# Sliding-window attention inside a hybrid block: six pieces of a software-pipelined step change places

## The chip, the cores and the metric

One core of a Trainium2 chip runs the whole program. The time is the device time of one execution in microseconds; a kernel's figure is the median of its runs.

## The reference

The block adds four layers to a residual stream of 4096 tokens (4 sequences of 1024) by 128 features, in float32: a gated delta-rule attention with its gated MLP, a two-layer transformer ("ffn"), a sliding-window attention with 16 heads, and the two-layer transformer again with the same weights. The change lies in the transformer's attention, which therefore runs four times (two layers, two calls). Cut to that part:

```python
h = shift_token(x)                    # half the features from the token before
q, k, v = split(h @ wqkv, 3)          # 8 heads of 64
q = l2norm(q) * qs
k = l2norm(k) * ksc
q, k = rotary_xpos(q, k)
sim = einsum('bhwid,bhwjd->bhwij', q_blocks * 8, k_blocks_and_previous)   # blocks of 64
attn = softmax(where(mask, -max, sim))
x = x + (attn @ v_blocks_and_previous) @ wo
```

## The kernel before

Engines run their own instruction streams in program order, and semaphores ("marks") tie them together; every order is written out by hand. `local_attention` handles 32 tiles of 128 tokens per round, one tile per step of a loop over `i` (STEPS), with the stages of four tiles in flight: in step `i` the projections belong to tile u = i + 2, the transposes of q and k and the scores to tile i + 1, the transposes of the probabilities p and the product with v to tile i, and the output transposes and output projection to tile i - 1.

What each engine does in a step, with the lines of the profile:

- TensorE (called PE there): the q and k projections (L2019, into banks 0 and 1), the v projection (L2029, bank 6), the transposes of p for even heads (L2083, half 0), of q (L2050, bank 7), of k (L2057, bank 6), of p for odd heads (L2083, half 1), of the output o (L2109, bank 7), the scores (a mask matmul L2067, then L2075), once in four steps the transposes of the next input group (L2010), the output projection (L2115), and the product of probabilities and values (L2100), even heads and then odd heads.
- ScalarE (ACT): square of q (L2163), copy of v out of bank 6 (L2168), square of k (L2163), copies of q (L2174), k (L2180), p even (L2186) and o (L2192), the next input group (L2155), then the eight exponentials (L2200).
- VectorE (DVE): normalizes the output of tile i - 1 (L2289, L2291), multiplies q and k by the rotation tables (L2235, L2239), sums the squares (L2245) and clips them (L2247), copies p odd (L2270), takes the maxima of the scores (L2275), computes the exponent's shift nb (L2281) and adds the output to the residual (L2300).
- GpSimd (POOL): the inverse root rn of the norms, a power (L1985), after the clip; the rotation sum (L1988); the scaled k (L1992).
- SyncE issues the DMAs, among them two a tile that lay out v for the masked product.

Waits that matter here. The k transposes write bank 6, which v used, and wait for its copy (`v_sb`). The output transposes write bank 7, which q used, and wait for its copy (`qt_sb`). The scores wait for both copies before their first matmul:

```python
def scores(u):
    pe.wait_ge(*qt_sb.upto(u))
    pe.wait_ge(*kt_sb.upto(u))
```

The second half of the product with v writes bank 7 and waits for the residual addition of the tile before (`y_sb.need(pe, u - 1)`). The v projection waits for the normalization of an earlier tile (`o_sb`). The sum of squares on VectorE waits for both squares of ScalarE (`q_sq`).

Of the kernel before, what the change touches and what calls it, by code (L numbers as in the profile page):

```python
# [1840 lines left out]
def local_attention(counts, buffers, shared, ps, first, loaded, l, src, src_ready, dst, held, w, c):  # L1841
# [70 lines left out]
    def within(u):  # L1912
        return 0 <= u < TILES
# [108 lines left out]
    def project_v(pe, u):  # L2022
        o_sb.need(pe, u - AHEAD - 1, 1)
        pe.wait_ge(*ht_sb.upto(u // GT))
        if u < AHEAD:
            v_sb.need(pe, u - 1)
        kt_sb.need(pe, u - AHEAD)
        tokens = ht[:, u // GT % 2, u % GT * P:(u % GT + 1) * P]
        pe.matmul(ps[:, B6, :], tokens, wqkv[:, 2 * INNER:3 * INNER], start=True, stop=True).then_inc(v_ps.sem, 1)  # L2029
# [10 lines left out]
    def tensor(pe, before, after):  # L2040
        ready.need(pe, 0 if first else -1)

        def transpose_q(u):
            pe.wait_ge(*rot_sb.upto(u))
            if u == 0 and before is not None:
                before.result_read(pe)
            o_sb.need(pe, u - 2, 2)
            qt_sb.need(pe, u - 1)
            for i in range(PAIRS):
                mm = pe.transpose(ps[:, B7, i * P:(i + 1) * P], rot[:, u % 2, 2 * i:2 * i + 2, :], ident[:])  # L2050
            mm.then_inc(qt_ps.sem, 1)

        def transpose_k(u):
            pe.wait_ge(*ks_sb.upto(u))
            v_sb.need(pe, min(u + 1, TILES - 1))
            for i in range(PAIRS):
                mm = pe.transpose(ps[:, B6, i * P:(i + 1) * P], ks[:, u % 2, 2 * i:2 * i + 2, :], ident[:])  # L2057
            mm.then_inc(kt_ps.sem, 1)
# [4 lines that stand above are left out]
            pt_even.need(pe, u - 2)  # L2063
            pt_odd.need(pe, u - 2)
            seen = maskb[:, int(u % NT > 0), :].unsqueeze(1).to_broadcast([P, PAIRS, P])
            for half in range(2):
                pe.matmul(ps[:, score_bank(u, half), :], identb[:], seen, start=True, stop=False, skip_group_check=True)  # L2067
            s = u % RING
            for i in range(PAIRS):
                for half in range(2):  # L2070
                    rows = slice(64 * half, 64 * half + 64)
                    own_then_previous = kt[rows, i, 2 * s - 1:2 * s + 1, :][:, ::-1, :] if s else kt[rows, i, 0:2 * RING:2 * RING - 1, :]
                    both = kt[rows, i, 2 * s:2 * s + 2, :]
                    for blk, keys in ((0, own_then_previous), (1, both)):
                        mm = pe.matmul(ps[64 * blk:64 * blk + 64, score_bank(u, half), i * P:(i + 1) * P],  # L2075
                                       qt[rows, u % 2, i, 64 * blk:64 * blk + 64], keys,
                                       start=False, stop=True, skip_group_check=True)
            mm.then_inc(s_ps.sem, 1)

        def transpose_p(u, half):  # L2080
            exp_sb.need(pe, u, half + 1)
            for i in range(PAIRS):
                mm = pe.transpose(ps[:, score_bank(u, half), i * P:(i + 1) * P], pr[:, u % 2, half, i, :], ident[:])  # L2083
            mm.then_inc(pt_ps.sem, 1)

        def attend(u, half):
            if half == 0:
                pe.wait_ge(*pt_even.upto(u))
                v_low[u % RING].need(pe, u // RING)
                v_up[(u - 1) % RING].need(pe, (u - 1) // RING)  # L2090
                kt_sb.need(pe, min(u + 1, TILES - 1))
                if u % GT == 1:
                    ht_sb.need(pe, min(u // GT + 1, GROUPS - 1))
            else:
                pe.wait_ge(*pt_odd.upto(u))
                y_sb.need(pe, u - 1)
            for i in range(PAIRS):
                head = 2 * i + half
                for blk, values in ((0, vm), (1, v)):
                    mm = pe.matmul(ps[64 * blk:64 * blk + 64, (B6, B7)[half], i * (DH + 1):(i + 1) * (DH + 1)],  # L2100
                                   pt[:, u % 2, half, i, 64 * blk:64 * blk + 64], values[:, u % RING, head, :],
                                   start=True, stop=True)
            mm.then_inc(o_ps.sem, 1)

        def transpose_o(u):
            pe.wait_ge(*o_sb.upto(u))
            qt_sb.need(pe, min(u + 2, TILES - 1))
            for i in range(4):
                mm = pe.transpose(ps[:, B7, i * P:(i + 1) * P], o[:, u % 2, 2 * i:2 * i + 2, :], ident[:])  # L2109
            mm.then_inc(ot_ps.sem, 1)  # L2110

        def project_out(u):
            pe.wait_ge(*ot_sb.upto(u))
            for i in range(4):
                mm = pe.matmul(ps[:, B7, 0:D], ot[:, u % 2, i, :], wo[:, i, :], start=i == 0, stop=i == 3)  # L2115
            mm.then_inc(y_ps.sem, 1)

        for i in STEPS:
            u = i + AHEAD
            if i == TILES - 1:  # L2120
                turned.need(pe, TILES - 1)
                q_sq.need(pe, TILES - 1)
                after.tensor_turn(pe)
            if 0 < u < TILES:
                project_qk(pe, u)
                project_v(pe, u)
            if within(i):
                transpose_p(i, 0)
            if within(i + 1):
                transpose_q(i + 1)  # L2130
                transpose_k(i + 1)
            if within(i):
                transpose_p(i, 1)
            if within(i - 1):
                transpose_o(i - 1)
            if within(i + 1):
                scores(i + 1)
            if i % GT == 1 and i // GT + 1 < GROUPS:
                transpose_h(pe, i // GT + 1)
            if i == TILES - 1:  # L2140
                after.tensor_first(pe)
            if within(i - 1):
                project_out(i - 1)
            if within(i):
                attend(i, 0)
                attend(i, 1)
            if i == TILES - 1:
                after.tensor_second(pe)

    def scalar(act, after):  # L2150
# [6 lines left out]
        def square(u, r):  # L2157
            if r == 0:
                act.wait_ge(*qk_ps.upto(u))
                sums.need(act, u - 1, 1)  # L2160
            else:
                turned.need(act, u, 1)
            act.activation(sq[:, r].rearrange("p h i -> p (h i)"), ps[:, QK + r, :], ACT.Square).then_inc(q_sq.sem, 1)  # L2163
# [7 lines left out]
        def copy_qt(u):  # L2171
            act.wait_ge(*qt_ps.upto(u))
            s_ps.need(act, u - 2)
            act.activation(qt[:, u % 2], ps[:, B7, :].rearrange("p (i k) -> p i k", k=P), ACT.Copy).then_inc(qt_sb.sem, 1)  # L2174
# [30 lines left out]
        for i in STEPS:  # L2205
            u = i + AHEAD
            if within(u):
                square(u, 0)
                copy_v(u)
                square(u, 1)  # L2210
            if within(i + 1):
                copy_qt(i + 1)
            if within(i + 1):
                copy_kt(i + 1)
            if within(i):
                copy_pt(i)
            if within(i - 1):
                copy_ot(i - 1)
            if i % GT == 1 and i // GT + 1 < GROUPS:
                copy_ht(i // GT + 1)  # L2220
            if within(i + 1):
                softmax(i + 1)
            if i == TILES - 1:
                after.scalar_first(act)
# [41 lines left out]
    def vector(dve, after):  # L2266
# [35 lines left out]
        for i in STEPS:  # L2302
            u = i + AHEAD
            if within(i - 1):
                normalize(i - 1, 0)
                normalize(i - 1, 1)
            if i == TILES - 1:
                after.vector_turned(dve)
            if 0 < u < TILES:
                turn(dve, u, 1)  # L2310
                turn(dve, u, 0)
            if 0 < u < TILES:
                squared_norms(dve, u)
            if within(i):
                copy_pt(i)
            if within(i + 1):
                maximum(i + 1)
            if within(i - 1):
                add(i - 1)
            if i in (TILES - 6, TILES - 5):  # L2320
                after.vector_moments(dve, i - (TILES - 6))
            if i == TILES - 2:
                after.vector_norms(dve)
# [660 lines left out]
```

## Time and profile before

| | |
|---|---|
| median of 3 runs | 3542.41 us |
| their range | 3537.34 to 3554.61 us |
| profiled execution, its time | 3554.61 us |
| its span | 3552.8 us |
| mean granted clock of TensorE | 0.967 |
| TensorE busy, share of the span | 3216.2 us, 91% |
| VectorE busy | 2667.2 us, 75% |
| ScalarE busy | 2063.5 us, 58% |
| GpSimd busy | 1797.5 us, 51% |

The span runs from the first to the last instruction of the profiled execution; its time also has what lies around it. The granted clock is the share of full speed that the throttle gave TensorE. Busy time counts a matmul until its last result has drained, so matmuls that follow each other overlap, and a busy TensorE is not one that works at its peak. In timelines, adjacent instructions of one line are merged with their count, and the bracket behind a row tells how long the engine was idle before it and what released it.

### The profile page before, as it was taken

Reading aid. Unit: us, or ns where it says so; the run is one execution under the profiler, and the core shown is the slowest. Engines: PE = TensorE matmul, PEld = TensorE weight load, DVE = VectorE, ACT = ScalarE, POOL = GpSimd, SP = SyncE. Lnnn points to the kernel's source line nnn. Section 1 sums busy time; section 2 is a strip of 40 time slices with the busy share of each in tenths; the row PEclk is TensorE's granted clock in tenths of the full one; section 3 lists DMA queues with packets and bytes.
Section 4 is the critical chain, followed back from the end, with each engine's and each line's share of the span. In section 5 each row is a group of like instructions: output and inputs, shape, how many; then the busy total and the mean of one; then the engine's idle time right before and its main releaser. Section 6 shows DMA issues by size and latency. Waiting matters only on the chain. (4 is left out here: it accounts for less than half of the span.)

```text
span 3552.8 us, 86970 instructions
## 1 busy us (share of the span) xinstructions
PE 3216.2 (91%) x32714; PEld 2447.4 (69%) x32714; DVE 2667.2 (75%) x5718; ACT 2063.5 (58%) x4823; POOL 1797.5 (51%) x1631
## 2 busy tenths in 40 slices
PE   4899999999999999978999999987899699999998
PEld 3678888888888888845776567655666477657665
DVE  5677777777777777657777677876999577767785
ACT  4466666666666666513776377733444377637772
POOL 3355555555555555434666266632122566526662
PEclk9699999999999999989999999997999899999999
DMA  4111111111111111032222322332222122132232
GB/s 132 24 27 27 29 27 27 27 27 27 27 27 27 27 27 25 12 112 75 48 58 57 97 56 49 76 84 57 72 53 56 43 49 71 48 92 55 50 76 75
DMA packets 406989, 182.42 MB, mean 51 GB/s; under 512 B 233552, under 2 KB 381744, under 8 KB 404016
## 3 DMA queue, kind: packets, MB, share of 16 engines
q1 hardware_dynamic: 406576, 176.87, 20.3%
q8 instruction: 265, 4.34, 0.5%
q14 instruction: 148, 1.21, 0.1%
HBM read 94.20 MB, written 40.12 MB: 38 GB/s over the span
## 5 line engine op out<-in xcount | busy, mean ns | idle before, releaser
L1205 POOL TENSOR_TENSOR delta_cv<-delta_cv,delta_last_tap 96x256 f32<-96x256 f32 (+1 forms) x384 | 331.5, 864 | 567.7 <-DVE delta_cv L1646 567.7
L1985 POOL TENSOR_TENSOR f_a_rn<-f_a_clip,held_minus_half 128x16 f32<-128x16 f32 x64 | 186.3, 2911 | 214.0 <-DVE f_a_clip L2247 185.8
L1985 POOL TENSOR_TENSOR g_a_rn<-g_a_clip,held_minus_half 128x16 f32<-128x16 f32 x64 | 186.3, 2911 | 213.5 <-DVE g_a_clip L2247 213.5
L1474 ACT ACTIVATE delta_cv<-delta_ps,delta_conv_qk 96x256 f32<-96x256 f32 x256 | 121.7, 476 | 239.2 <-PE delta_ps L1299 238.2
L2200 ACT ACTIVATE f_a_pr<-f_ps,f_a_nb,f_a_rn 128x128 f32<-128x128 f32 x512 | 185.9, 468 | 126.3 <-DVE f_a_nb L2281 126.3
L2200 ACT ACTIVATE g_a_pr<-g_ps,g_a_nb,g_a_rn 128x128 f32<-128x128 f32 x512 | 185.9, 468 | 123.5 <-DVE g_a_nb L2281 123.5
L1638 DVE SCALAR_TENSOR_TENSOR delta_cv<-delta_ps,delta_conv_qk,delta_cv 96x256 f32<-96x256 f32 x256 | 122.1, 477 | 174.3 <-ACT delta_last_tap L1476 172.2
L1243 PE MATMUL delta_ps<-delta_state,delta_qk 96*128 96x192 f32 x1024 | 198.8, 338 | 24.6 <-issue 24.0
L1243 PEld LDWEIGHTS delta_ps<-delta_state,delta_qk 96*128 96x128 f32 x1024 | 165.6, 192 | 34.8 <-issue 31.3
L1988 POOL TENSOR_TENSOR f_a_rot_c<-f_a_rot_c,f_a_rot_s 128x1024 f32<-128x1024 f32 x64 | 150.4, 2351 | 0.0
L1988 POOL TENSOR_TENSOR g_a_rot_c<-g_a_rot_c,g_a_rot_s 128x1024 f32<-128x1024 f32 x64 | 150.4, 2351 | 0.0
L1638 DVE SCALAR_TENSOR_TENSOR delta_cv<-delta_ps,delta_conv_v,delta_cv 128x256 f32<-128x256 f32 x192 | 92.1, 480 | 77.5 <-ACT delta_last_tap L1476 75.6
L2235 DVE TENSOR_TENSOR g_a_rot_c<-g_ps,held_table 128x512 f32<-128x512 f32 x128 | 87.8, 686 | 82.4 <-POOL g_a_rot_c L1988 48.3
L2235 DVE TENSOR_TENSOR f_a_rot_c<-f_ps,held_table 128x512 f32<-128x512 f32 x128 | 87.8, 686 | 74.5 <-POOL f_a_rot_c L1988 48.3
L1474 ACT ACTIVATE delta_cv<-delta_ps,delta_conv_v 128x256 f32<-128x256 f32 x192 | 90.9, 473 | 85.3 <-PE delta_ps L1299 85.2
L1494 ACT ACTIVATE delta_vt<-delta_cv 128x256 f32<-128x256 f32 x192 | 80.0, 417 | 99.8 <-POOL delta_cv L1205 83.7
L1224 POOL TENSOR_TENSOR delta_o<-delta_o,delta_gate 128x768 f32<-128x768 f32 x64 | 116.0, 1815 | 43.0 <-ACT delta_gate L1503 23.6
L2019 PE MATMUL g_ps<-held_wqkv,g_a_ht 128*128 128x512 f32 x256 | 129.0, 627 | 3.2 <-ACT g_a_ht L2155 1.9
L1299 PE MATMUL delta_ps<-delta_ht,delta_wv 128*128 128x259 f32 x384 | 120.5, 403 | 12.2 <-DVE delta_cv L1646 12.2
L1646 DVE SCALAR_TENSOR_TENSOR delta_cv<-delta_ps,delta_conv_qk,delta_cv 96x256 f32<-96x256 f32 x256 | 122.9, 480 | 9.1
L2019 PE MATMUL f_ps<-held_wqkv,f_a_ht 128*128 128x512 f32 x256 | 127.1, 619 | 0.0
L514 DVE RECIPROCAL window_rs<-window_ps 128x256 f32<-128x256 f32 x64 | 112.1, 1751 | 16.2 <-PE window_ps L406 15.3
(349 smaller groups left out, 10319.4 us busy)
## 6 DMA issues: line engine op xcount, KB each, us to landing
f_a_vm<-f_a_v SPq DMA_DIRECT2D x128, 130.0 KB, 2.3
g_a_vm<-g_a_v SPq DMA_DIRECT2D x128, 130.0 KB, 2.3
delta_gd<-delta_dram_row SPq DMA_DIRECT2D x16, 1024.0 KB, 4.9
window_vm<-window_v SPq DMA_DIRECT2D x64, 128.0 KB, 2.4
f_m_x<-y SPq DMA_DIRECT2D x24, 256.0 KB, 3.6
delta_dram_inv<-delta_sub SPq DMA_DIRECT2D x16, 256.0 KB, 2.1
f_m_more<-x SPq DMA_DIRECT2D x16, 256.0 KB, 4.2
held_table<-const_rotation SPq DMA_DIRECT2D x4, 1024.0 KB, 6.8
```

What stands on the lines that cost most here:

```text
L1205: pool.tensor_tensor(cv[0:M, t % 3], cv[0:M, t % 3], last_tap[0:M, t % 3], ALU.add).then_inc(summed.sem, 1)
L1224: pool.tensor_tensor(mine, mine, gate[:, HB * i * DV:HB * (i + 1) * DV], ALU.mult).then_inc(o_gated.sem, 1)
L1243: mm = pe.matmul(ps[0:M, 2 * i + j // 2, j % 2 * DV:(j % 2 + 1) * DV], lhs(h), rhs(h), start=True, stop=True)
L1299: mm = pe.matmul(ps[0:rows_of(k), conv_bank(t), 0:3 + U], lhs, ht[:, n % 3], start=True, stop=True)
L1474: e = act.activation(cv[0:M, t % 3], ps[0:M, conv_bank(t), 0:U], ACT.Copy, scale=taps[:, 0:1])
L1638: dve.scalar_tensor_tensor(out=mine, in0=ps[0:M, conv_bank(t), 1:1 + U], scalar=wts[:, 1:2], in1=mine, op0=ALU.mult, op1=ALU.add).then_inc ...
L1646: dve.scalar_tensor_tensor(out=mine, in0=ps[0:M, conv_bank(t), 2:2 + U], scalar=wts[:, 2:3], in1=mine, op0=ALU.mult, op1=ALU.add).then_inc ...
L1985: pool.tensor_tensor(rn[:, u % 2], clip[:, u % 2], minus_half[:], ALU.pow).then_inc(rn_sb.sem, 1)
L1988: pool.tensor_tensor(rot[:, u % 2], rot_c[:, u % 2], rot_s[:, u % 2], ALU.add).then_inc(rot_sb.sem, 1)
L2019: mm = pe.matmul(ps[:, QK + n, :], tokens, wqkv[:, n * INNER:(n + 1) * INNER], start=True, stop=True)
L2200: e = act.activation(pr[:, u % 2, half, i, :], ps[:, score_bank(u, half), i * P:(i + 1) * P], ACT.Exp, bias=nb[:, u % 2, half, i:i + 1], s ...
L2235: dve.tensor_tensor(rot_c[:, u % 2, r * H:(r + 1) * H, :], ps[:, QK + r, :].rearrange("p (h i) -> p h i", i=DH), cos, ALU.mult)
```

## The change

Six pieces change places on three engines, inside the step of the loop; nothing is added or removed. TensorE: the transposes of p even go ahead of the v projection, and those of p odd ahead of those of k. ScalarE: the copy of q goes ahead of the square of k. VectorE: the copy of p odd goes ahead of the sum of squares and the clip.

```diff
@@ -2123,14 +2123,16 @@
                 after.tensor_turn(pe)
             if 0 < u < TILES:
                 project_qk(pe, u)
-                project_v(pe, u)
             if within(i):
                 transpose_p(i, 0)
+            if 0 < u < TILES:
+                project_v(pe, u)
             if within(i + 1):
                 transpose_q(i + 1)
-                transpose_k(i + 1)
             if within(i):
                 transpose_p(i, 1)
+            if within(i + 1):
+                transpose_k(i + 1)
             if within(i - 1):
                 transpose_o(i - 1)
             if within(i + 1):
@@ -2207,9 +2209,10 @@
             if within(u):
                 square(u, 0)
                 copy_v(u)
-                square(u, 1)
             if within(i + 1):
                 copy_qt(i + 1)
+            if within(u):
+                square(u, 1)
             if within(i + 1):
                 copy_kt(i + 1)
             if within(i):
@@ -2309,10 +2312,10 @@
             if 0 < u < TILES:
                 turn(dve, u, 1)
                 turn(dve, u, 0)
+            if within(i):
+                copy_pt(i)
             if 0 < u < TILES:
                 squared_norms(dve, u)
-            if within(i):
-                copy_pt(i)
             if within(i + 1):
                 maximum(i + 1)
             if within(i - 1):
```

TensorE's stream in a step of the first round, before (f_ps is the accumulator memory, f_a_ht the transposed input, f_a_pr the probabilities, f_a_rot_c the rotated q and k, f_a_ks the scaled k, f_a_o the output):

```order
L2019 MATMUL f_ps<-held_wqkv,f_a_ht 128x512 x2
L2029 MATMUL f_ps<-held_wqkv,f_a_ht 128x512
L2083 MATMUL f_ps<-held_ident,f_a_pr 128x128 x4
L2050 MATMUL f_ps<-held_ident,f_a_rot_c 128x128 x4
L2057 MATMUL f_ps<-held_ident,f_a_ks 128x128 x4
L2083 MATMUL f_ps<-held_ident,f_a_pr 128x128 x4
L2109 MATMUL f_ps<-held_ident,f_a_o 128x128 x4
L2067 MATMUL f_ps<-held_maskb,held_identb 128x512 x2
```

and of the change at the same place:

```order
L2019 MATMUL f_ps<-held_wqkv,f_a_ht 128x512 x2
L2083 MATMUL f_ps<-held_ident,f_a_pr 128x128 x4
L2029 MATMUL f_ps<-held_wqkv,f_a_ht 128x512
L2050 MATMUL f_ps<-held_ident,f_a_rot_c 128x128 x4
L2083 MATMUL f_ps<-held_ident,f_a_pr 128x128 x4
L2057 MATMUL f_ps<-held_ident,f_a_ks 128x128 x4
L2109 MATMUL f_ps<-held_ident,f_a_o 128x128 x4
L2067 MATMUL f_ps<-held_maskb,held_identb 128x512 x2
```

Both groups of L2083 have moved up by one place, one over the v projection (L2029) and one over the transposes of k (L2057).

ScalarE's stream in the same step, before (f_a_sq takes the squares):

```order
L2163 ACTIVATE f_a_sq<-f_ps 128x512
L2168 ACTIVATE f_a_v<-f_ps 128x8x64
L2163 ACTIVATE f_a_sq<-f_ps 128x512
L2174 ACTIVATE f_a_qt<-f_ps 128x512
L2180 ACTIVATE f_a_kt<-f_ps 128x4x128
```

and of the change, whose lines are numbered two higher:

```order
L2165 ACTIVATE f_a_sq<-f_ps 128x512
L2170 ACTIVATE f_a_v<-f_ps 128x8x64
L2176 ACTIVATE f_a_qt<-f_ps 128x512
L2165 ACTIVATE f_a_sq<-f_ps 128x512
L2182 ACTIVATE f_a_kt<-f_ps 128x4x128
```

The copy of q and the second square have changed places; the copy of k is still the third piece after the copy of v.

## Rows read from the trace of the kernel before

**Rows 1.** Windows of 100 us: busy us (count) by engine, clock, DMA.

```profile
1700.00:1800.00 100.00, 98.92 (x1111) 70.81 (x1110) 78.81 (x154) 72.87 (x167) 68.13 (x33) 1.00 0.23 55
...
2500.00:2600.00 100.00, 90.17 (x1757) 64.02 (x1755) 94.80 (x122) 45.25 (x47) 21.59 (x15) 1.00 0.27 76
```

**Rows 2.** TensorE's timeline, two steps: start us, us, engine, line, operation, count.

```profile
1844.63 1.98 PE L2019 MATMUL f_ps<-held_wqkv,f_a_ht 128*128 128x512 f32 x4
1846.46 1.02 PE L2029 MATMUL f_ps<-held_wqkv,f_a_ht 128*128 128x512 f32 x2
1847.31 0.60 PE L2083 MATMUL f_ps<-held_ident,f_a_pr 128*128 128x128 f32 x4
1847.75 0.60 PE L2050 MATMUL f_ps<-held_ident,f_a_rot_c 128*128 128x128 f32 x4
1848.26 0.63 PE L2057 MATMUL f_ps<-held_ident,f_a_ks 128*128 128x128 f32 x4
1848.72 0.60 PE L2083 MATMUL f_ps<-held_ident,f_a_pr 128*128 128x128 f32 x4
1849.23 0.63 PE L2109 MATMUL f_ps<-held_ident,f_a_o 128*128 128x128 f32 x4
1849.70 0.59 PE L2067 MATMUL f_ps<-held_maskb,held_identb 128*128 128x512 bf16 x2
...
1852.81 0.22 PE L2100 MATMUL f_ps<-f_a_v,f_a_pt 128*64 128x65 f32 x1
1853.17 0.24 PE L2100 MATMUL f_ps<-f_a_vm,f_a_pt 128*64 128x65 f32 x1
...
1853.79 1.98 PE L2019 MATMUL f_ps<-held_wqkv,f_a_ht 128*128 128x512 f32 x4
...
1860.41 0.66 PE L2010 MATMUL f_ps<-held_ident,f_a_h 128*128 128x128 f32 x4
...
1863.05 1.13 PE L2019 MATMUL f_ps<-held_wqkv,f_a_ht 128*128 128x512 f32 x2
```

**Rows 3.** ScalarE's timeline, first of these steps.

```profile
1847.51 0.60 ACT L2168 ACTIVATE f_a_v<-f_ps 128x512 f32<-128x512 f32 x1 [0.26 <-PE f_ps L2029]
...
1848.49 0.60 ACT L2174 ACTIVATE f_a_qt<-f_ps 128x512 f32<-128x512 f32 x1
1848.96 0.62 ACT L2180 ACTIVATE f_a_kt<-f_ps 128x512 f32<-128x512 f32 x1
```

**Rows 4.** VectorE's timeline, first of these steps.

```profile
1849.06 1.21 DVE L2245 TENSOR_REDUCE f_a_ss<-f_a_sq 128x16 f32<-128x1024 f32 x1
...
1850.39 0.69 DVE L2270 COPY f_a_pt<-f_ps 128x512 f32<-128x512 f32 x1
1851.39 1.23 DVE L2275 TENSOR_REDUCE f_a_nmx<-f_ps 128x8 f32<-128x1024 f32 x1 [0.32 <-PE f_ps L2075]
1852.65 0.17 DVE L2281 TENSOR_TENSOR f_a_nb<-f_a_nmx,f_a_rn 128x8 f32<-128x8 f32 x1
1852.74 0.28 DVE L2300 TENSOR_TENSOR f_a_y<-f_ps,f_a_x 128x128 f32<-128x128 f32 x1
```

**Rows 5.** GpSimd's timeline, first of these steps: the power, the rotation sum.

```profile
1850.55 2.91 POOL L1985 TENSOR_TENSOR f_a_rn<-f_a_clip,held_minus_half 128x16 f32<-128x16 f32 x1 [2.74 <-DVE f_a_clip L2247]
1853.43 2.35 POOL L1988 TENSOR_TENSOR f_a_rot_c<-f_a_rot_c,f_a_rot_s 128x1024 f32<-128x1024 f32 x1
```

**Rows 6.** GpSimd's and VectorE's timelines, first nb of the first round.

```profile
1655.99 2.34 POOL L1988 TENSOR_TENSOR f_a_rot_c<-f_a_rot_c,f_a_rot_s 128x1024 f32<-128x1024 f32 x1
...
1656.52 1.83 DVE L2281 TENSOR_TENSOR f_a_nb<-f_a_nmx,f_a_rn 128x8 f32<-128x8 f32 x1
```

**Rows 7.** ScalarE's, GpSimd's and VectorE's timelines, start of the second round.

```profile
2032.65 0.60 ACT L2174 ACTIVATE f_a_qt<-f_ps 128x512 f32<-128x512 f32 x1 [3.23 <-PE f_ps L2050]
...
2032.58 2.91 POOL L1985 TENSOR_TENSOR f_a_rn<-f_a_clip,held_minus_half 128x16 f32<-128x16 f32 x1
...
2038.78 0.22 DVE L2281 TENSOR_TENSOR f_a_nb<-f_a_nmx,f_a_rn 128x8 f32<-128x8 f32 x1
```

## The prediction

> **What bounds the kernel now.** Start with the kernel by stage: in a table of windows the attention rounds show TensorE busy 98.92% at a granted clock of 1.00 [rows 1], and it is tempting to stop there. But a busy matmul is one that has not drained, not one that streams, so I read the starts of one step in TensorE's timeline instead. Step from tile to tile: 1844.63 to 1853.79, 9.16 us [rows 2]. The next step carries the four extra transposes of L2010, which are half a microsecond of TensorE work (their neighbours of the same kind are spaced 0.44 apart), and still takes only 9.26 (1853.79 to 1863.05). So TensorE has room somewhere between the scores and the next projection, and a cycle over several engines sets the step.
>
> Follow that cycle through the engines' timelines. The mask matmul opens the scores at 1849.70 [rows 2]. The scores done, VectorE takes the maximum (1851.39), the shift nb (1852.65) and the residual sum (1852.74, ended 1853.02) [rows 4]. The second half of the attention product waits for that sum and starts at 1853.17 [rows 2], 0.15 later; the q/k projection follows at 1853.79. From the projection on TensorE runs back to back: v at +1.83, transpose of p at +2.68. ScalarE copies v at 1847.51, 0.03 after the v matmuls end (1846.46 + 1.02), and then issues three more pieces, a square, the q copy (1848.49) and the k copy (1848.96) [rows 3]. The k copy ends at 1849.58, and the mask matmul starts 0.12 later. In the code both the q and the k copy are waited for ahead of the mask matmul, so this is a release, with no slack in front: the transposes before it also end just then (1849.23 + 0.47). The chain of a step is therefore q/k projection, v projection, copy of v, two more pieces of ScalarE, copy of k, mask, scores, maximum, sum, second half of the attention, next projection. The page's chain of waits ends in the last stage and says little about this loop.
>
> **The change, part by part.** Zero of the step is 1844.63, the start of the q/k projection.
>
> TensorE, first edit. The four transposes of p (half 0) go ahead of the v projection. They take 0.44 (1847.31 to 1847.75) [rows 2]. The probabilities they read were ready long before, so they start at once and v starts 0.44 later, at +2.27 instead of +1.83. Nothing behind them gains: the copy of those transposes on ScalarE stands after the k copy as before.
>
> ScalarE. The copy of v moves from 1847.51 to 1847.95. Behind it q copy and square change places, but the k copy is still the third piece after it: 1848.96 - 1847.51 = 1.45 [rows 3], so it starts at 1849.40. The other path to it gives the same time: v copy ends 1848.55, the k transposes start 0.15 later as now (1848.11 to 1848.26), take 0.63, and the copy follows at about 1849.4. It ends at 1850.02, and the mask matmul starts at 1850.14 instead of 1849.70: +0.44.
>
> TensorE, second edit. The transposes of p (half 1) go ahead of those of k. They fit: v issues until +3.13, q transposes to +3.57, p to +4.01, and k may start at +4.07. What it removes is a stall of some 0.07 before the k transposes (0.51 between 1847.75 and 1848.26 where 0.44 is the work) and perhaps one like it before those of o (1848.72 to 1849.23) [rows 2]. Worth nothing, since TensorE then waits for the k copy anyway, about 0.45 at the mask.
>
> VectorE. Copy of p ahead of the norms' sum. The copy starts at the place of the sum (1849.06), so the sum starts some 0.61 later, at 1849.67 (0.69 of the copy less the 0.08 by which VectorE's pieces overlap, as nb's end at 1852.82 and the next start at 1852.74); the second square on ScalarE, now last, ends near 1849.55 and is in time. The sum (1.21) and the clip end near 1851.1 [rows 4], the maximum is due at 1851.83: hidden. GpSimd's power, rotation sum and k scaling start 0.61 later after the clip, of which it was idle 2.74 a step [rows 5]. The scaled k is ready 0.17 later in the step than now (0.61 - 0.44), with more than that to spare since the k transposes moved 0.44.
>
> Everything after the mask keeps its distances, so the step becomes 9.16 + 0.44 = 9.60. Steps that count: four attention rounds (two in each transformer block) of 32 tiles, 31 intervals each. I leave out the first two (no earlier tile's output yet; v is finished before ScalarE comes to it), the two in which VectorE also takes the next stage's moments (v waits there for VectorE, and the transposes of p fill that hole), and the last (no projection in it). 26 x 4 = 104 intervals x 0.44 = **+45.8**.
>
> Start of a round. In the step before the first scores ScalarE now has to copy q (2032.65) ahead of the second square, which earlier was done while it waited. The square moves to 2033.13, ends 2033.73, the sum of norms (1.21) and clip to 2035.2, and GpSimd's power starts at 2035.3 instead of 2032.58 [rows 7]. Its rotation sum (2.35, 2.88 after the power's start) then runs from 2038.15 to 2040.5. VectorE's first nb is due at 2038.78. In the trace an nb that meets a rotation sum stands until it ends: 1.83 us instead of 0.17, ended 1658.35, where the rotation sum ended 1658.33 [rows 6]. So nb ends at 2040.5 and not at 2039.00: +1.5, and the exponentials start that much later. In the next interval GpSimd's 0.6 lag reaches the transposes of q and k, which already wait for it there: up to +0.6. Three rounds: 3 x 2.1 = **+6.3**. The bound below is 0, if nb gets in first. The first round has this collision already; a later rotation sum may free one nb there, between 0 and -1.7: I take **-0.8**.
>
> The Trainium skill, "SBUF — State Buffer", section "Who interferes with whom", says that a DVE instruction with two SBUF inputs contends with a GpSimd instruction that reads SBUF, and that whoever issues first gets the shared pair for the whole instruction. By that rule nb should also stand behind the power, which now would end at +9.44 against nb at +8.45: that alone would add about 0.83 a step. The trace disagrees for the power: nb at 1852.65 takes 0.17 inside the power of 1850.55 to 1853.46 [rows 4, 5]; for the rotation sum it agrees [rows 6]. The sum goes by the rows.
>
> In the steady step nb and the rotation sum stay apart: nb at +8.45, the rotation sum at +9.4 (now +8.02 and +8.80). End of a round: +0.17 from the clip, 4 x 0.17 = **+0.7**. Moments steps: taken as 0; the moments' last operation and the later rotation sum may come close to each other there, and either can go first, so I allow the 0.61 either way for each round, 2.4 in all.
>
> Sum: 45.8 + 6.3 - 0.8 + 0.7 = **+52.0**. On the profiled execution (3554.6, of which the span is 3552.8 and 1.8 lies around it) that is 3606.6. That execution was the slowest of three; on their median of 3542.4 it gives **3594.4**.
>
> **Rivals.**
> *Queues in better order (faster).* If the mask matmul is not really released by the k copy but only happens to follow it, the step is TensorE's, and the change takes away its stalls: 0.07 before the k transposes, 0.07 before the o transposes, and 0.05 of slow starts behind them, 0.19 x 104 = 20: 3523. For it: 98.92% busy, and the tie at the mask. Against: the extra transposes cost 0.10 of their 0.49. It decides if the mask starts earlier than 0.1 after the k copy's end. 6%.
> *Absorbed.* TensorE stands some 0.31 before the second half of the attention: 0.36 from the piece of 1852.81 to 1853.17, less the 0.05 of a piece [rows 2]. If only that idle were the buffer of the shift, 0.44 - 0.31 = 0.13 would be left, 104 x 0.13 + 6 = 20: 3562. Against: that wait is for VectorE's sum, which itself follows the scores and moves with them. 7%.
> *Port in every step.* If nb does stand behind the power where it now lies later, by the 0.83 above: 3594 + 86 = 3680. Against: 0.17 in the row. 3%.
> My forecast has the other 84%. The clock is no rival: another stretch holds 1.00 at 90.17% busy [rows 1], and the changed step has TensorE busy near 94%.
>
> **How the numbers follow.** A measurement of this kernel can tell about 0.5% (18 us) from no change. The forecast's own range is 3594 +- 12: the three runs span 3537 to 3555, the start and moments terms give +-6. The 80% range leans down toward the absorbed case: 3570 to 3612. Faster by over 0.5%: 6%, the first rival. Within 0.5%: 4%, half of the absorbed case. Slower: the rest, 90%.
>
> **What would show it.** Right: the maximum's starts 9.6 apart; v copy at +3.32; TensorE idle some 0.45 before the mask matmul, released by the k copy; square at 2033 delayed and a first nb of 1.7 us in rounds two to four. Wrong: the mask matmul starting while the k copy runs; steps of 9.16 or less; the k transposes waiting for GpSimd; nb over 0.2 in the steady step; a v projection that starts at +1.83.

## The result and the profile after

The changed kernel takes 3597.54 us (median of 4 runs, 3591.72 to 3601.11), the kernel before 3540.07 (4 runs, one more than above): a ratio of 1.0152, 95% interval 1.012 to 1.0184. It is slower, by 57 us on the medians; a growth of 52.0, to 3594, was forecast.

The profiled execution of the change took 3593.64 us, its span 3591.9. That is only 39.1 more than the 3552.8 of before, so the first thing to do is to cut the span where the change acts. From the first maximum of a round to its last, the four attention rounds took 289.39, 284.95, 284.97 and 284.96 us before and 300.07, 298.68, 298.62 and 299.53 after, 52.6 more in all. The stretches between the rounds and the one behind the last agree within 0.2 us each. What remains is the stage ahead of the first round, which the change does not touch: 13.8 us shorter in the profile after. Two windows of that stage show a difference that goes with it. The profile before:

```profile
1000.00:1200.00 200.00, 186.49 (x1850) 161.31 (x1846) 156.88 (x345) 134.76 (x364) 106.70 (x141) 0.97 0.12 24
1200.00:1400.00 200.00, 188.52 (x1729) 164.46 (x1729) 153.20 (x343) 129.78 (x345) 112.44 (x147) 0.97 0.12 25
```

and after (us, busy us and count of the five engines, granted clock, DMA):

```profile
1000.00:1200.00 200.00, 185.76 (x1884) 160.78 (x1881) 160.78 (x350) 135.79 (x366) 109.80 (x143) 1.00 0.12 25
1200.00:1400.00 200.00, 187.65 (x1719) 162.87 (x1718) 153.08 (x344) 134.68 (x360) 111.56 (x147) 0.99 0.13 25
```

TensorE was granted less of its clock in these stretches of the profile before (0.97 against 1.00 and 0.99). Over all twelve profiles of this case the first maximum comes between 1639.43 and 1655.26, and the latest is that of the kernel before. So a difference of 14 us between two spans need not come from an edit, and the times of rounds are the better ruler here. That the clock makes up all of it is not shown.

Attention rounds, busy and clock (same columns; before: [rows 1]):

```profile
1700.00:1800.00 100.00, 95.85 (x1075) 67.02 (x1067) 74.67 (x147) 69.19 (x159) 66.71 (x32) 1.00 0.21 49
```

TensorE lost 3 points of its busy time (the forecast had it near 94) and kept its clock at 1.00, as the forecast assumed from the other stretch of [rows 1].

One steady step after, TensorE (start us, us, engine, line, operation; before: [rows 2]):

```profile
1875.71 1.98 PE L2019 MATMUL f_ps<-held_wqkv,f_a_ht 128*128 128x512 f32 x4
1877.53 0.60 PE L2083 MATMUL f_ps<-held_ident,f_a_pr 128*128 128x128 f32 x4
1877.97 1.02 PE L2029 MATMUL f_ps<-held_wqkv,f_a_ht 128*128 128x512 f32 x2
1878.83 0.60 PE L2050 MATMUL f_ps<-held_ident,f_a_rot_c 128*128 128x128 f32 x4
...
1880.26 0.63 PE L2109 MATMUL f_ps<-held_ident,f_a_o 128*128 128x128 f32 x4
1881.19 0.59 PE L2067 MATMUL f_ps<-held_maskb,held_identb 128*128 128x512 bf16 x2 [0.31 <-issue]
...
1885.28 1.55 PE L2019 MATMUL f_ps<-held_wqkv,f_a_ht 128*128 128x512 f32 x3
```

ScalarE in the same step (before: [rows 3]):

```profile
1879.03 0.60 ACT L2170 ACTIVATE f_a_v<-f_ps 128x512 f32<-128x512 f32 x1 [0.70 <-PE f_ps L2029]
1879.52 0.59 ACT L2176 ACTIVATE f_a_qt<-f_ps 128x512 f32<-128x512 f32 x1
...
1880.47 0.62 ACT L2182 ACTIVATE f_a_kt<-f_ps 128x512 f32<-128x512 f32 x1
```

VectorE (before: [rows 4]):

```profile
1873.32 1.23 DVE L2278 TENSOR_REDUCE f_a_nmx<-f_ps 128x8 f32<-128x1024 f32 x1 [0.74 <-PE f_ps L2075]
1874.58 0.17 DVE L2284 TENSOR_TENSOR f_a_nb<-f_a_nmx,f_a_rn 128x8 f32<-128x8 f32 x1
...
1880.13 0.68 DVE L2273 COPY f_a_pt<-f_ps 128x512 f32<-128x512 f32 x1
1880.73 1.21 DVE L2248 TENSOR_REDUCE f_a_ss<-f_a_sq 128x16 f32<-128x1024 f32 x1
...
1882.89 1.23 DVE L2278 TENSOR_REDUCE f_a_nmx<-f_ps 128x8 f32<-128x1024 f32 x1 [0.74 <-PE f_ps L2075]
```

GpSimd (before: [rows 5]):

```profile
1872.66 2.91 POOL L1985 TENSOR_TENSOR f_a_rn<-f_a_clip,held_minus_half 128x16 f32<-128x16 f32 x1 [3.16 <-DVE f_a_clip L2250]
1875.54 2.35 POOL L1988 TENSOR_TENSOR f_a_rot_c<-f_a_rot_c,f_a_rot_s 128x1024 f32<-128x1024 f32 x1
```

The step is 9.57 long (1875.71 to 1885.28, and 1873.32 to 1882.89 between maxima). The v projection starts at +2.26 where it was +1.83, its copy at +3.32, the k copy at 1880.47 and ends at 1881.09; the mask matmul starts 0.10 later. Ahead of it the transposes of o, which take 0.44 to 0.5, began at 1880.26, so TensorE stood for some 0.45. The bracket of the mask matmul names no releaser ("issue") and counts 0.31, because it starts at the end of the last drain; that the k copy is what it waits for is read from the code and from the 0.10. VectorE waits 0.74 for the scores: the sum of squares and the clip behind the copy of p are done in time. The nb of 1874.58 takes 0.17.

Start of the second round after: ScalarE, GpSimd and VectorE (before: [rows 7]).

```profile
2029.55 0.60 ACT L2176 ACTIVATE f_a_qt<-f_ps 128x512 f32<-128x512 f32 x1 [3.71 <-PE f_ps L2050]
2030.04 0.59 ACT L2165 ACTIVATE f_a_sq<-f_ps 128x512 f32<-128x512 f32 x1
```

```profile
2032.17 2.91 POOL L1985 TENSOR_TENSOR f_a_rn<-f_a_clip,held_minus_half 128x16 f32<-128x16 f32 x1 [2.66 <-DVE f_a_clip L2250]
2035.05 2.35 POOL L1988 TENSOR_TENSOR f_a_rot_c<-f_a_rot_c,f_a_rot_s 128x1024 f32<-128x1024 f32 x1
```

```profile
2034.41 1.23 DVE L2278 TENSOR_REDUCE f_a_nmx<-f_ps 128x8 f32<-128x1024 f32 x1 [2.32 <-PE f_ps L2075]
2035.67 1.75 DVE L2284 TENSOR_TENSOR f_a_nb<-f_a_nmx,f_a_rn 128x8 f32<-128x8 f32 x1
```

The second square waits behind the copy of q (2030.04), the power starts 2.6 after ScalarE's copy of q began and no longer with it, the rotation sum runs from 2035.05 to 2037.40, and the first nb, due at 2035.67, stands 1.75 us until 2037.42. The interval to the next maximum is 10.17 instead of 8.65. In rounds three and four that nb lasted 1.68 and 1.67. By the Trainium skill's "SBUF — State Buffer", "Who interferes with whom" (whoever issues first keeps the shared pair for the whole instruction) this is what should happen, and the trace agrees for the rotation sum; for the power it still does not (the nb of 1874.58 falls into the one of 1872.66 and takes 0.17).

### The profile page after: what moved, and what is told of

Its sections match the earlier page's. It is cut to its first block and busy times, and to the rows that moved or that the text cites. A ratio compares the mean times of both kernels' runs of the same rounds, so it can differ in the third digit from the quotient of the medians.

```text
span 3591.9 us, 86970 instructions
## 1 busy us (share of the span) xinstructions
PE 3217.1 (90%) x32714; PEld 2426.5 (68%) x32714; DVE 2675.9 (74%) x5718; ACT 2061.6 (57%) x4823; POOL 1796.2 (50%) x1631
```

## The experiments

Steps below are the distances between the starts of two maxima of VectorE in the steady part of a round, those of the step with the input group's transposes left out. Before: 9.15; the change: 9.57. "Starts" are the first two of these distances in a round, "moments steps" the two in which VectorE also takes the next stage's moments. Where a time is said to be of a single run, it is one value without an interval; the argument rests on the steps, which agree within about 0.02 in nearly all steady intervals of a profile.

**The first edit alone.** On the kernel before:

```diff
             if 0 < u < TILES:
                 project_qk(pe, u)
-                project_v(pe, u)
             if within(i):
                 transpose_p(i, 0)
+            if 0 < u < TILES:
+                project_v(pe, u)
```

> The kernel before with one edit alone: the transposes of p even go ahead of the v projection on TensorE. My theory (the cycle runs through v projection, copy of v, copy of k, mask matmul): the steady step is 9.57, as in the change, and not 9.15; the starts of the rounds keep their 8.65 and 8.62 and the moments steps their 10.13, since VectorE and ScalarE keep their order; about +43 us, ratio near 1.012. Rival (the lateness of the sum of squares and of GpSimd makes the step longer): step 9.15, no difference.

Measured: ratio 1.011 (1.0093 to 1.0127), step 9.59, starts 8.65 and 8.62. The theory's step and total held. The first moments step did not: 9.71, not 10.13. The last interval of a round, of which nothing was forecast, fell from 8.70 to 8.29.

**The first edit undone.** The change, with the v projection back ahead of the transposes of p even.

```diff
                 project_qk(pe, u)
+                project_v(pe, u)
             if within(i):
                 transpose_p(i, 0)
-            if 0 < u < TILES:
-                project_v(pe, u)
```

> The change with the v projection put back ahead of the transposes of p even; all other edits stay. My theory: steady step 9.15 again; what is left is the starts (+2.0 in each of rounds two to four, -1.0 in round one), the second moments step (+0.6 a round) and the last interval of a round (+0.6 instead of +0.2, since the clip is late and the maximum is not): about +10 us, ratio 1.002 to 1.004. Rival (the other reordered pieces also cost in each step): step above 9.2. Rival (they remove TensorE stalls): step below 9.1 and faster than before by 10 us or more.

Measured: ratio 1.0152 (1.0133 to 1.0171), as slow as the whole change; step 9.51. My theory, that the step returns to 9.15, is refuted, and so is the rival of removed stalls; the rival that the other pieces cost too (a step above 9.2) came true. Only 0.06 of the 0.42 went away, so some other edit costs nearly as much by itself. Which, the next three show.

**ScalarE's edit alone.** The copy of q ahead of the second square, on the kernel before:

```diff
                 copy_v(u)
-                square(u, 1)
             if within(i + 1):
                 copy_qt(i + 1)
+            if within(u):
+                square(u, 1)
```

> The kernel before with ScalarE's edit alone: the copy of q ahead of the second square. My theory: steady step 9.15; at the start of rounds two to four the second square waits behind the copy of q, GpSimd's rotation sum falls on VectorE's first nb, which lasts about 1.7 instead of 0.22, and the first interval is 10.15 instead of 8.65; the second interval stays near 8.6, because the clip there is late only by what is left of it. Rival (the long first nb comes from VectorE's edit): first interval 8.65.

Measured, a single run: 3591.56 us (3542.30 for the kernel before, measured beside it), step 9.51, where I had expected 9.15. TensorE and ScalarE in a steady step:

```profile
1865.14 0.60 PE L2050 MATMUL f_ps<-held_ident,f_a_rot_c 128*128 128x128 f32 x4
```

```profile
1864.91 0.60 ACT L2168 ACTIVATE f_a_v<-f_ps 128x512 f32<-128x512 f32 x1 [0.26 <-PE f_ps L2029]
1865.78 0.60 ACT L2174 ACTIVATE f_a_qt<-f_ps 128x512 f32<-128x512 f32 x1 [0.28 <-PE f_ps L2050]
...
1866.75 0.60 ACT L2180 ACTIVATE f_a_kt<-f_ps 128x512 f32<-128x512 f32 x1
```

With v projected at its old place, v's copy is done before the transposes of q are, and the copy of q stands 0.28 for them ([0.28 <-PE]); before, the square filled that time. From the start of v's copy to that of the k copy it is now 1.84 instead of 1.45. The starts missed too: the first intervals of rounds two to four were 11.28, 10.91 and 9.71 (10.15 expected) and the second ones 10.55, 10.41 and 8.82 (about 8.6 expected). The first nb took 1.74, 1.23 and 1.29, and in two of these rounds the second nb stood as well (2.13 and 1.99).

**TensorE's second edit alone.** Transposes of p odd ahead of those of k, on the kernel before:

```diff
                 transpose_q(i + 1)
-                transpose_k(i + 1)
             if within(i):
                 transpose_p(i, 1)
+            if within(i + 1):
+                transpose_k(i + 1)
```

> The kernel before with TensorE's second edit alone: the transposes of p odd ahead of those of k. My theory: the k transposes end 0.3 later (they started at +3.63, after a stall of 0.07; now at about +4.0), the k copy is released by them and not by its place in ScalarE's queue, the mask matmul follows: step about 9.45 instead of 9.15. Rival (my prediction's account, by which this edit is free): 9.15.

Measured, a single run: 3568.48 us (before, beside it: 3548.39), step 9.41. TensorE and ScalarE:

```profile
1866.56 0.60 PE L2057 MATMUL f_ps<-held_ident,f_a_ks 128*128 128x128 f32 x4
```

```profile
1865.45 0.60 ACT L2169 ACTIVATE f_a_v<-f_ps 128x512 f32<-128x512 f32 x1 [0.26 <-PE f_ps L2029]
...
1867.20 0.60 ACT L2181 ACTIVATE f_a_kt<-f_ps 128x512 f32<-128x512 f32 x1 [0.17 <-PE f_ps L2057]
```

The transposes of k start at 1866.56, 1.11 after v's copy began instead of 0.75, and the k copy waits 0.17 for them. The edit that my prediction called worth nothing costs 0.26 a step.

**VectorE's edit alone.** Copy of p odd ahead of the sum of squares, on the kernel before:

```diff
-            if 0 < u < TILES:
-                squared_norms(dve, u)
             if within(i):
                 copy_pt(i)
+            if 0 < u < TILES:
+                squared_norms(dve, u)
```

> The kernel before with VectorE's edit alone: copy of p odd ahead of the sum of squares. My theory: steady step 9.15, since the sum is done before the maximum is due; GpSimd starts 0.6 later; the second interval of a round is up to 0.6 longer, the second moments step 0.6 longer, the last interval 0.6 longer, the first keeps 8.65: about +6 us. But the odd p are transposed last here, at about +4.1, so the copy may wait some 0.2 for them and the sum be late by 0.8. Rival (GpSimd's lateness reaches the k transposes in each step): step 9.3 or more.

Measured, a single run: 3615.77 us (before, beside it: 3548.39), step 9.70, the slowest of all. Follow one turn of the loop, VectorE, then GpSimd, then TensorE:

```profile
1867.70 0.69 DVE L2270 COPY f_a_pt<-f_ps 128x512 f32<-128x512 f32 x1 [0.74 <-PE f_ps L2083]
...
1877.40 0.69 DVE L2270 COPY f_a_pt<-f_ps 128x512 f32<-128x512 f32 x1 [0.85 <-PE f_ps L2083]
```

```profile
1869.81 2.91 POOL L1985 TENSOR_TENSOR f_a_rn<-f_a_clip,held_minus_half 128x16 f32<-128x16 f32 x1 [3.29 <-DVE f_a_clip L2247]
1872.68 2.36 POOL L1988 TENSOR_TENSOR f_a_rot_c<-f_a_rot_c,f_a_rot_s 128x1024 f32<-128x1024 f32 x1
1875.18 1.04 POOL L1992 TENSOR_TENSOR f_a_ks<-f_a_rot_c,f_a_rn 128x512 f32<-128x512 f32 x1
```

```profile
1876.28 0.66 PE L2057 MATMUL f_ps<-held_ident,f_a_ks 128*128 128x128 f32 x4 [0.52 <-POOL f_a_ks L1992]
1876.77 0.49 PE L2083 MATMUL f_ps<-held_ident,f_a_pr 128*128 128x128 f32 x3
```

The copy of p odd (1867.70, after 0.74 of waiting) leads to sum, clip, power, rotation sum and scaled k (ended 1876.22); the transposes of k, which waited 0.52 for it, start 0.06 later, those of p odd at 1876.77, and the next copy at 1877.40: 9.70 us round. Nothing in this circle has slack, though no engine in it is busy all the time. I had looked at GpSimd's idle time and forgotten that the copy, put first, waits for a transpose that itself waits for GpSimd. The step of 9.15 that I had forecast is refuted, and the rival (GpSimd's lateness reaches the k transposes, 9.3 or more) came true, by this road.

**VectorE's edit with TensorE's second.**

```diff
-                transpose_k(i + 1)
             if within(i):
                 transpose_p(i, 1)
+            if within(i + 1):
+                transpose_k(i + 1)
...
-                squared_norms(dve, u)
             if within(i):
                 copy_pt(i)
+            if 0 < u < TILES:
+                squared_norms(dve, u)
```

> Two edits together, VectorE's (copy of p odd first) and TensorE's second (transposes of p odd ahead of those of k), on the kernel before. Alone they gave steps of 9.70 and 9.41. My theory: VectorE's edit alone closes a loop (copy of p odd, sum of squares, clip, GpSimd's power, rotation sum and k scaling, k transposes, p odd transposes, copy of p odd), and the other edit opens it, so that together the step is the longer of what is left, 9.41, and neither 9.70 nor the sum 9.96. Rival (costs of the edits add): 9.9 or more. Rival (GpSimd's lateness, not the loop, costs): 9.70.

Measured, a single run: 3582.47 us (before, beside it, also a single run: 3543.53), step 9.41, as the theory has it: the longer of the remaining paths, not a sum, and the loop is open.

This also reads the experiment with the first edit undone. What that one kept is this pair and ScalarE's edit; the pair gives 9.41, ScalarE's edit alone 9.51, and all three together gave 9.51, the larger of the two.

**ScalarE's old order at the start of a round only.** On the change:

```diff
                 copy_v(u)
+            if i < 0 and within(u):
+                square(u, 1)
             if within(i + 1):
                 copy_qt(i + 1)
-            if within(u):
+            if i >= 0 and within(u):
                 square(u, 1)
```

> The change, with ScalarE's old order kept in the two steps before the first tile of a round (second square ahead of the copy of q), and the new order from then on. My theory: the first nb of rounds two to four lasts 0.22 again and their first interval is 8.65 instead of 10.15; the steady step stays 9.57. Rival (the long first nb comes from the other edits): 10.15.

Measured, a single run: 3590.61 us (before, beside it: 3548.39). GpSimd and VectorE, the start of the second round:

```profile
2032.18 2.35 POOL L1988 TENSOR_TENSOR f_a_rot_c<-f_a_rot_c,f_a_rot_s 128x1024 f32<-128x1024 f32 x1
```

```profile
2034.24 1.22 DVE L2280 TENSOR_REDUCE f_a_nmx<-f_ps 128x8 f32<-128x1024 f32 x1 [6.04 <-PE f_ps L2075]
2035.50 0.22 DVE L2286 TENSOR_TENSOR f_a_nb<-f_a_nmx,f_a_rn 128x8 f32<-128x8 f32 x1
...
2042.89 1.23 DVE L2280 TENSOR_REDUCE f_a_nmx<-f_ps 128x8 f32<-128x1024 f32 x1 [0.49 <-PE f_ps L2075]
```

The rotation sum is over at 2034.53, ahead of the first nb, which takes 0.22, and the interval is 8.65; in rounds three and four it was 8.67 and 9.11. In round four nb still took 0.68, which I had not expected; the run with TensorE's second edit alone, where ScalarE's order is the old one, has the same 0.68 and 9.11 there, so this rest is not ScalarE's. The steady step stayed 9.57. So the long nb of the change comes from the order of two ScalarE pieces in the two steps ahead of a round's first tile, through the time at which GpSimd begins. The second interval stayed long (9.15, 9.10 and 9.15, before 8.62).

**Filling TensorE's wait.** On the kernel before, the q half of the next projection goes into the idle time ahead of the second half of the attention product:

```diff
                 attend(i, 0)
+                if u + 1 < TILES:
+                    project_qk(pe, u + 1, (0, 1))
                 attend(i, 1)
```

> The kernel before with the q half of the next tile's q/k projection moved up ahead of the second half of the attention product, where TensorE stands about 0.31 waiting for VectorE's residual sum. My theory: that wait is part of the cycle, and filling it starts k and v projections 0.3 earlier, so the steady step falls from 9.15 to about 8.85; the step with the input group's transposes has little of that idle and stays near 9.26; 78 steps x 0.3 = 23 us faster, ratio 0.993 to 0.994. Rival (ScalarE's exponentials or VectorE set the step): step stays at 9.1 to 9.15.

Measured: ratio 1.0026 (1.0011 to 1.0041), step 9.14; the step with the input transposes grew from 9.26 to 9.53. TensorE:

```profile
1845.96 1.12 PE L2019 MATMUL f_ps<-held_wqkv,f_a_ht 128*128 128x512 f32 x2
1847.02 0.27 PE L2101 MATMUL f_ps<-f_a_vm,f_a_pt 128*64 128x65 f32 x1
...
1847.63 1.13 PE L2019 MATMUL f_ps<-held_wqkv,f_a_ht 128*128 128x512 f32 x2
1848.59 0.59 PE L2030 MATMUL f_ps<-held_wqkv,f_a_ht 128*128 128x512 f32 x1
```

The idle time is gone, but the q half takes 1.06 and the k half 0.96 up to the next group, 2.02 together, where the undivided four matmuls took 1.83 (1844.63 to 1846.46, [rows 2]). The 0.19 and the pause of 0.15 before the q half (1845.81, the last product's start, to 1845.96) eat what was filled. That left open whether the wait was in the cycle at all.

**Removing TensorE's wait.** On the kernel before, the output projection goes to bank 0 except for a round's last two tiles, so that the attention product need not wait for the sum that empties bank 7 (the waits for bank 0 are added where it is written, and the sum reads from there):

```diff
+    def y_bank(t):
+        return QK if t < TILES - 2 else B7
...
-                y_sb.need(pe, u - 1)
+                if u > 0 and y_bank(u - 1) == B7:
+                    y_sb.need(pe, u - 1)
...
-                mm = pe.matmul(ps[:, B7, 0:D], ot[:, u % 2, i, :], wo[:, i, :], start=i == 0, stop=i == 3)
+                mm = pe.matmul(ps[:, y_bank(u), 0:D], ot[:, u % 2, i, :], wo[:, i, :], start=i == 0, stop=i == 3)
```

> The kernel before, its output projection written into accumulator bank 0 (where q was) instead of bank 7, for all but the last two tiles of a round, so that the second half of the attention product no longer waits for VectorE's residual sum; the order of the work is the old one. My theory (that wait is part of the cycle; the split of the q/k projection filled it, but only with the cost of changing between the two kinds of matmul): nothing is added here, so the steady step falls by the whole idle, from 9.15 to 8.85, the step with the input group's transposes stays near 9.2; about 20 us faster, ratio 0.993 to 0.995. Rival (after the split's result: something else, ScalarE's exponentials or VectorE's sums, holds the step at 9.15 whatever TensorE's idle is): step 9.15 with the idle moved to another place.

Measured: 3521.98 us (median of 6 runs), ratio 0.9929 (0.9916 to 0.9941), step 8.79, faster than both kernels. TensorE before:

```profile
1852.35 0.27 PE L2100 MATMUL f_ps<-f_a_vm,f_a_pt 128*64 128x65 f32 x1
```

TensorE and VectorE in this run:

```profile
1872.17 0.27 PE L2105 MATMUL f_ps<-f_a_vm,f_a_pt 128*64 128x65 f32 x1
...
1873.25 1.12 PE L2023 MATMUL f_ps<-held_wqkv,f_a_ht 128*128 128x512 f32 x2
```

```profile
1871.22 1.23 DVE L2284 TENSOR_REDUCE f_a_nmx<-f_ps 128x8 f32<-128x1024 f32 x1 [0.32 <-PE f_ps L2079]
...
1872.56 0.28 DVE L2309 TENSOR_TENSOR f_a_y<-f_ps,f_a_x 128x128 f32<-128x128 f32 x1
...
1880.01 1.23 DVE L2284 TENSOR_REDUCE f_a_nmx<-f_ps 128x8 f32<-128x1024 f32 x1 [0.33 <-PE f_ps L2079]
```

From the start of the attention product (1872.17) to the next projection it is 1.08, before it was 1.44 (1852.35 to 1853.79), and the whole 0.36 came off the step. VectorE's sum of 1872.56 is no longer waited for there. So that wait was a part of the cycle, as the prediction read it; only the filling had been a poor way to use it. The last intervals of rounds two to four went the other way in this profile: 10.24, 10.14 and 10.24 for 8.70. At the end of the second round TensorE, busy for 0.20, 0.45 and 0.66 of the three microseconds before 2294, was granted 0.61 of its clock in the next and then 0.50.

**Both at once.** The same bank edit on the change, everything else as in the change.

> The change with the output projection in bank 0, as in the experiment that put it there on the kernel before (step 8.79). My theory: the piece of the cycle that the change lengthens (v projection to mask matmul) and the piece that the bank shortens (scores to next q/k projection) lie one behind the other, so both act in full: 9.57 - 0.36 = 9.21, some 38 us below the change. Rival (the change's TensorE idle at the mask is the same slack as that before the attention product): step stays above 9.4.

Measured, a single run: 3572.51 us (before, beside it, also a single run: 3543.53), step 9.21. The two pieces lie one behind the other in the cycle: + 0.42 and - 0.36 both act in full.

## Why the prediction came out, and where its steps failed

- *What bounds the kernel.* Held: the cycle over v projection, copy of v, copy of k, mask, scores, maximum, sum and attention product. Removing one wait of it took 0.36 off the step, and holding back its v projection put 0.44 on. The prediction had put that wait at 0.31.
- *The first edit, +0.44 a step.* Alone it measures 9.59 - 9.15 = 0.44. In the whole change the step grew by 0.42. The k copy's end is followed by the mask matmul after 0.10 and not 0.12: of the old 0.12 some 0.02 was TensorE's own, so "no slack" was off by that (an estimate from these two gaps). 104 x 0.42 = 43.3 instead of 45.8.
- *ScalarE's edit, no cost in the step.* Right only in the company of the first edit. The count of pieces (third after v's copy) did not ask whether the q copy can start; with v early it cannot, and the edit alone costs 0.36: the q transposes begin 0.23 after v's copy (1865.14 against 1864.91). In the change the transposes of p stand ahead of v, those of q follow v directly and begin 0.20 before its copy (1878.83 against 1879.03); they end at 1879.43, and the q copy of 1879.52 is not held. The term came right by 0.09 that nobody had worked out: luck.
- *TensorE's second edit, worth nothing.* Failed as a statement on the edit: alone it costs 0.26. In the change it is hidden, and, by the run of the two edits together, it does a service that I did not see: it opens the loop that VectorE's edit closes.
- *VectorE's edit, hidden.* Held in the change (0.74 of waiting for the scores), failed for the edit alone, which costs 0.55 through GpSimd.
- *Start of rounds two to four, +2.1 each.* Held: the first two intervals together grew by 2.04, 1.97 and 1.95, 6.0 in all, by the mechanism named. The long nb goes away with ScalarE's old order. The 0.5 in the second interval comes from VectorE's edit, as forecast: on the kernel before, with it and TensorE's second edit, that interval is 9.15, 9.10 and 9.14, with TensorE's second alone 8.62. Round one: -1.0 for -0.8.
- *Moments steps, 0 with 0.6 either way.* They came out just beyond the upper end: 10.22 and 10.75 against 10.12 and 10.16, 2.8 in four rounds where 2.4 was allowed. The forecast had the moments' last operation and the rotation sum perhaps come close to each other. They had met already before the change, which the prediction did not take from the trace. Before, GpSimd and VectorE in the second of these steps:

```profile
1918.72 2.35 POOL L1988 TENSOR_TENSOR f_a_rot_c<-f_a_rot_c,f_a_rot_s 128x1024 f32<-128x1024 f32 x1
```

```profile
1919.51 1.59 DVE L2646 TENSOR_SCALAR f_m_ms<-f_m_mv 128x4 f32<-128x4 f32 x1
```

  After:

```profile
1915.10 2.35 POOL L1988 TENSOR_TENSOR f_a_rot_c<-f_a_rot_c,f_a_rot_s 128x1024 f32<-128x1024 f32 x1
```

```profile
1915.21 2.27 DVE L2649 TENSOR_SCALAR f_m_ms<-f_m_mv 128x4 f32<-128x4 f32 x1
```

  The moments' last operation, 0.79 after the rotation sum's start before and 0.11 after, stood until about the sum's end both times: 1.59 us (1.56 in the first of the two steps), then 2.27 (1.74). So a later rotation sum could only add here, unless it came behind the operation. That happened with VectorE's edit alone, where the operation took 0.17 and the moments steps of round one were 9.71.
- *End of a round, +0.17.* Held in three rounds (8.88 for 8.70); in the fourth it was 9.80, where each group of four transposes lasted 1.04 to 1.06 us and not 0.60 to 0.66: TensorE, busy for a quarter of the microsecond before, was granted 0.50 of its clock, the lower level of 1.2 GHz, from 3503 to 3506. 1.6 in all for 0.7.

Sum: 43.3 + 6.0 - 1.0 + 2.8 + 1.6 = 52.7, the 52.6 by which the rounds grew. The total of 52.0 was met partly because two errors of 2 to 3 us had opposite signs. On the medians it is 57, with 42 to 65 allowed by the interval; the missing 5 have no place in the one profile and may be scatter of the untouched first stage, which is not shown. None of the rivals was seen.

The larger lesson is in the second experiment. The forecast of the whole was right, and the account, that one edit does it and the rest is free, was wrong: I had worked out each edit on top of those before it, found nothing more, and called the later ones free. Put alone, all four cost: 0.44, 0.26, 0.36 and 0.55; together 0.42.

## What to carry to other kernels

In a loop pipelined over several engines, find the closed chain that sets the step and ask of each moved piece where it lies on that chain; a stall elsewhere is worth nothing, and a wait on it can be worth its full length. Here another bank for the result gave back all of it (0.36), and filling it gave 0.01. Costs of reorderings inside one stretch of such a chain combined here as the longest path does, so undoing one edit tells little about its share: test each alone too. Edits on two stretches one behind the other added up. When a piece is put earlier on an in-order engine, look at what releases it as well as at what it holds up, for such a swap can close a loop that no engine's busy share shows.

## What the runs showed of the hardware beyond the forecast

- A q/k projection of 1.83 in one piece took 2.02 in two pieces with an attention product (64 x 65 tiles) between them. The row of two full matmuls right behind a product lasts 1.12 or 1.13 us, that of two such matmuls of the v projection 1.02. This fits a cost of some 0.1 at each change of kind (an estimate from these rows), which no run isolated.
- A 128 x 4 operation of VectorE that meets GpSimd's 2.35 us rotation sum stood until its end, 1.56 to 2.27 us in the rows above, and took 0.17 where it came first; a 128 x 8 one inside GpSimd's 2.91 us power took 0.17.
- The same untouched stage differed by 13.8 us between two executions, with granted clocks of 0.97 against 0.99 to 1.00 in two of its windows.
